# First attention of a gated block: a second, key-major score product with turned row maxima, and one exponential per four heads

### What does this kernel compute?

```python
x = x + tanh(g_xattn[0]) * L0_xattn(layernorm(x), ctx, mask, ...)   # 8 heads of 8 in 4 patches
x = x + tanh(g_ffn[0])   * L0_ffn(layernorm(x), w, ...)             # fp8-rounded product
x = x + tanh(g_xattn[1]) * L1_xattn(layernorm(x), ctx, ...)         # 32 heads, 8 kv heads
x = x + tanh(g_ffn[1])   * L1_ffn(layernorm(x), A, B, Wr, br)       # 8 low-rank experts

# L0_xattn, W = 128 columns a patch, dh = 8
q, k = Wq @ qp + bq, Wk @ qp + bk;  val = Wv @ vp + bv
scores = einsum('bhdi,bhdj->bhij', qh, kh) / sqrt(dh)
scores = where(mask > 0, scores, -1e9)
o = gelu(einsum('bhij,bhdj->bhdi', softmax(scores), vh))
out = (Wo @ o + bo) * mask

# L0_ffn: the weight and the input are divided by their scales, clipped to 448 and rounded to fp8,
# multiplied, and the product is rounded in the same way
```

### What does the change do?

The 128 partitions now hold four slots of 32 rows, each with two heads (a row of the mask and two rows for the maxima beside them), and a unit is four heads of a patch. TensorE makes the scores query-major, VectorE takes the negated maxima (nmx), TensorE turns them by a matmul with the identity, VectorE adds them to the queries (qs), and TensorE makes the scores a second time, keys on the partitions, with the maxima taken off already. One exponential covers the unit's 512 columns. The value product takes its output as it is; a column of ones beside the values gives the sums, and outputs of 64 rows are transposed, divided by the sums and transposed back. The keys and queries of the first patch are made ahead of the others. GpSimd does the rounding of the first three weight chunks, and the product of the second attention's values moves behind that of y0. The second attention is the same but for its numbering.

```diff
...
+            def scores0(u):
+
+                w = u // 2
+                if w == 0:
+                    pe.wait_ge(S["k0"], TWO)
+                else:
+                    pe.wait_ge(S["k0_act"], min(w, 2) * TWO)
+                pe.wait_ge(S["q0"], min(w, 1) + 1)
+                if u >= PAIRS:
+                    pe.wait_ge(S["probs0"], u - PAIRS + 1)
+                for s in range(2):
+                    at = slot_at(u, s)
+                    mm(PAIR[u % PAIRS][:, s, 0:HALF].rearrange("p (a j) -> p a j", a=TWO), q0[at, w * P:(w + 1) * P],
+                       k0[at, w, :, :], start=True, stop=True).then_inc(S["scores0"], 1)
+
+            def add_max(u):
+
+                pe.wait_ge(S["nmx"], u + 1)
+                if u > 0:
+                    pe.wait_ge(S["qs"], u)
+                mm(A[half_at(u), 0:P], nmx[:, u, :], ident, start=True, stop=True)\
+                    .then_inc(S["mt_mm"], 1)
+
+            def flipped(u):
+
+                pe.wait_ge(S["qs"], u + 1)
+                w = u // 2
+                for two in range(TWO):
+                    for s in range(2):
+                        at = slot_at(u, s)
+                        last = mm(PAIR[u % PAIRS][:, s, two * P:(two + 1) * P], k0[at, w, two, :],
+                                  qs[at, w * P:(w + 1) * P], start=True, stop=True)
+                        if two == TWO - 1:
+                            last.then_inc(S["flipped"], 1)
+
+            def values0(w, two):
+
+                pe.wait_ge(S["probs0"], 2 * w + 2)
+                if w == 0 and two == 0:
+                    pe.wait_ge(S["v0"], 1)
+                if w > 0 and two == 0:
+                    pe.wait_ge(S["oraw"], w)
+                for half in range(2):
+                    u = 2 * w + half
+                    for s in range(2):
+                        last = mm(O0[w][slot_at(u, s), 0:P], v0[:, w, 2 * side(u) + s, two, :],
+                                  prob[:, u % P_BUFS, TWO * s + two, :], start=two == 0, stop=two == TWO - 1)
+                if two == TWO - 1:
+                    last.then_inc(S["pv0"], 1)
+
+            def last_values0(u):
+
+                w = u // 2
+                pe.wait_ge(S["probs0"], u + 1)
+                for two in range(TWO):
+                    for s in range(2):
+                        last = mm(O0[w][slot_at(u, s), 0:P], v0[:, w, 2 * side(u) + s, two, :],
+                                  prob[:, u % P_BUFS, TWO * s + two, :], start=two == 0, stop=two == TWO - 1)
+                if u % 2 == 1:
+                    last.then_inc(S["pv0"], 1)
+
+            def out0_flip(w):
+
+                if w < 2:
+                    pe.wait_ge(S["oraw"], w + 1)
+                else:
+                    pe.wait_ge(S["oraw_dve"], w - 1)
+                    pe.wait_ge(S["on0"], w)
+                pe.transpose(O0T[w], oraw[:, w, :], ident).then_inc(S["o0t_mm"], 1)
+
+            def out0_back(w):
+
+                pe.wait_ge(S["on0"], w + 1)
+                pe.transpose(ON0T[0:E0, w * P:(w + 1) * P], on0[:, w, :], ident).then_inc(S["on0t_mm"], 1)
...
+            for u in range(UNITS):
+                flipped(u)
+                if u == 0:
+                    keys0_mm(2)
+                if u == 1:
+                    pe.wait_ge(LD["ctxn"], 16)
+                    pe.wait_ge(S["k0_act"], 2 * TWO)
+                    for w in range(WIN):
+                        last = mm(V0P[:, w * E0:(w + 1) * E0], ctxn[:, w * P:(w + 1) * P], w0[:, WV0:WV0 + E0],
+                                  start=True, stop=True)
+                    last.then_inc(S["v0_mm"], 1)
+                if u == 4:
+                    pe.wait_ge(S["probs0"], 4)
+                    out0_flip(0)
+                if u + 2 < UNITS:
+                    scores0(u + 2)
+                if u == 6:
+                    pe.wait_ge(S["probs0"], 6)
+                    out0_flip(1)
+                if u + 1 < UNITS:
+                    add_max(u + 1)
+                if u >= 2:
+                    values0((u - 2) // 2, u % 2)
+            last_values0(UNITS - 2)
+            last_values0(UNITS - 1)
+            out0_flip(WIN - 2)
+            out0_flip(WIN - 1)
+            pe.wait_ge(LD["wkv1"], 16)
+            pe.wait_ge(LD["ctxt"], 16)
+            for w in range(WIN - 1):
+                out0_back(w)
+            keys1_mm(0)
+            out0_back(WIN - 1)
+            for c in range(1, NCH):
+                keys1_mm(c)
...
+            def probs0(u):
+                act.wait_ge(S["flipped"], 2 * (u + 1))
+                if u >= P_BUFS:
+                    act.wait_ge(S["pv0"], (u - P_BUFS) // 2 + 1)
+                act.activation(prob[:, u % P_BUFS, :, :].rearrange("p (s a) i -> p s (a i)", s=2),
+                               PAIR[u % PAIRS][:, :, 0:HALF], ACT.Exp, scale=SCALE0).then_inc(S["probs0"], 1)
+
+            def out0_copy(w):
+                act.wait_ge(S["pv0"], w + 1)
+                act.activation(oraw[:, w, :], O[:, 0:P], ACT.Copy).then_inc(S["oraw"], 1)
+
+            def keys0(n):
+
+                act.wait_ge(S["k0_mm"], n + 1)
+                windows = slice(1, 2) if n == 1 else slice(2, WIN)
+                cols = (windows.stop - windows.start) * P
+                for two in range(TWO):
+                    act.activation(k0[:, windows, two, :], K0P[n][:, 0:cols].rearrange("p (w j) -> p w j", j=P),
+                                   ACT.Identity, bias=cst[:, BK + two:BK + two + 1],
+                                   scale=cst[:, PICK + two:PICK + two + 1]).then_inc(S["k0_act"], 1)
+
+            def queries0(n):
+
+                act.wait_ge(S["q0_mm"], n + 1)
+                at = slice(0, P) if n == 0 else slice(P, DM)
+                act.activation(q0[:, at], Q0P[n][:, 0:at.stop - at.start], ACT.Identity, bias=cst[:, BQ:BQ + 1]).then_inc(S["q0"], 1)
...
+            queries0(0)
+            keys0(1)
+            queries0(1)
+            probs0(0)
+            keys0(2)
+            probs0(1)
+            weight_size(0)
...
+            def row_max0(u):
+                dve.wait_ge(S["scores0"], 2 * (u + 1))
+                dve.tensor_reduce(nmx[:, u, :].rearrange("p (s c) -> p s c", s=2)[:, :, MAX_ROW:MAX_ROW + TWO],
+                                  PAIR[u % PAIRS][:, :, 0:HALF].rearrange("p s (a j) -> p s a j", a=TWO), AX_X,
+                                  ALU.max, negate=True).then_inc(S["nmx"], 1)
+
+            def shifted_queries(u):
+                at = slice(u // 2 * P, (u // 2 + 1) * P)
+                dve.wait_ge(S["mt_mm"], u + 1)
+                dve.wait_ge(S["q0"], min(u // 2, 1) + 1)
+                dve.tensor_tensor(qs[half_at(u), at], A[half_at(u), 0:P], q0[half_at(u), at], ALU.add)\
+                    .then_inc(S["qs"], 1)
+
+            def out0_copy(w):
+                dve.wait_ge(S["pv0"], w + 1)
+                dve.tensor_copy(oraw[:, w, :], O0[w][:, 0:P]).then_inc(S["oraw_dve"], 1)
+
+            def out0_scale(w):
+                dve.wait_ge(S["o0t_mm"], w + 1)
+                heads = O0T[w].rearrange("p (h c) -> p h c", h=H0)
+                dve.reciprocal(rec0[:, w, :], heads[:, :, SUM_COL]).then_inc(S["rec0"], 1)
+                dve.wait_ge(S["rec0"], w + 1)
+                dve.tensor_tensor(on0[:, w, :].rearrange("p (h d) -> p h d", h=H0), heads[:, :, 0:DH0],
+                                  rec0[:, w, :].unsqueeze(2).to_broadcast([P, H0, DH0]), ALU.mult)\
+                    .then_inc(S["on0"], 1)
...
+            def weight_round(c):
+
+                dve.wait_ge(S["ws"], c + 1)
+                dve.wait_ge(S["wa"], c + 1)
+                dve.scalar_tensor_tensor(out=wt[:, c, :], in0=wa[:, c, :], scalar=FP8_FLOOR, in1=ws[:, c, :],
+                                         op0=ALU.max, op1=ALU.subtract).then_inc(S["wt"], 1)
+                dve.wait_ge(S["wt"], c + 1)
+                dve.scalar_tensor_tensor(out=wu[:, c, :], in0=wa[:, c, :], scalar=FP8_FLOOR, in1=wt[:, c, :],
+                                         op0=ALU.max, op1=ALU.subtract).then_inc(S["wu_dve"], 1)
...
+            for u in range(UNITS):
+                row_max0(u)
+                if u == 6:
+                    out0_scale(0)
+                shifted_queries(u)
+            out0_scale(1)
+            out0_copy(2)
+            out0_scale(2)
+            out0_copy(3)
+            out0_scale(3)
+            dve.tensor_copy(identb[:, :], ident).then_inc(S["identb"], 1)
...
+            weight_round(NCH - 1)
...
-                pool.tensor_scalar(ws[:, c, :], wf8[:, c, :], inv[:, 1:2], None, ALU.mult).then_inc(S["ws"], 1)
+                pool.tensor_scalar(ws[:, c, :], wf8[:, c, :], inv[:, 1:2], 1.0, ALU.mult, ALU.mult).then_inc(S["ws"], 1)
+
+            def weight_round(c):
+
+                pool.wait_ge(S["wa"], c + 1)
+                pool.tensor_scalar(wm[:, c, :], wa[:, c, :], SIZE_MAX, FP8_FLOOR, ALU.min, ALU.max).then_inc(S["wm"], 1)
+                pool.wait_ge(S["wm"], c + 1)
```

(170 more changed lines are left out.)

241 lines of the change are left out of this document (83 added, 158 removed).

### What does the profiler show before the change?

The page is one execution under the profiler, slowest core; times in us unless marked ns, Lnnn a source line. Parts: engine busy times, 40 slices in busy tenths (PEclk is TensorE's granted clock), DMA queues, the critical chain, the costliest instruction groups (busy, mean ns, idle before and its releaser), DMA issues.

```text
span 73.7 us, 1338 instructions; the slowest of 8 cores (73.0 to 73.7 us)
## 1 busy us (share of the span) xinstructions
PE 62.2 (84%) x430; PEld 37.1 (50%) x430; DVE 52.0 (71%) x127; ACT 42.3 (57%) x173; POOL 29.8 (40%) x38
## 2 busy tenths in 40 slices
PE   5999797398998578999499899999799998998450
PEld 2334465374765336643175289776465553446120
DVE  0079977977999489999949973656899884064440
ACT  0610249999989995983339321399999910112300
POOL 6230049999455799507100020006959730002000
PEclk9999999965899999999999999999999999999999
DMA  0958899999830000000000000000000000000004
GB/s 8 273 69 203 288 371 406 316 348 330 308 118 0 0 4 0 0 0 0 0 9 0 0 0 0 0 0 0 0 0 9 4 0 0 0 0 0 0 0 142
DMA packets 2312, 5.91 MB, mean 80 GB/s; under 512 B 385, under 2 KB 897, under 8 KB 2050
## 3 DMA queue, kind: packets, MB, share of 16 engines
q1 hardware_dynamic: 2016, 5.69, 24.4%
q10 hardware_dynamic: 290, 0.15, 0.7%
HBM read 5.57 MB, written 0.26 MB: 79 GB/s over the span
## 4 chain that ended last, share of the span: by engine, by line
PE 34%; DVE 21%; ACT 17%; DMA 12%; issue 7%; POOL 3%; SPq 1%; DVEq 1%; ACTq 0%
DMA wf<-in_wf 12%; ACT prob L445 11%; PE SC L218 7%; PE SC L305 5%; PE PT L235 4%; PE O L289 3%; ACT wa L468 3%; PE O L270 2%; DVE bn L557 2%; POOL rs L821 2%; DVE nmax L613 2%; DVE probt L624 2%; PE PT L427 2%; DVE wt L635 2%; PE A L270 2%
## 5 line engine op out<-in xcount | busy, mean ns | idle before, releaser
L445 ACT ACTIVATE prob<-SC,nmax 128x128 f32<-128x128 f32 x64 | 22.8, 422 | 2.8 <-DVE nmax L613 2.8
L826 POOL TENSOR_TENSOR prob<-prob,prec 128x512 f32<-128x512 f32 x14 | 14.7, 1059 | 10.8 <-DVE prec L618 10.8
L445 ACT ACTIVATION_READ_ACCUMULATOR prob<-SC,nmax 128x1 f32 x64 | 16.6, 263 | 0.0
L613 DVE TENSOR_REDUCE nmax<-SC 128x4 f32<-128x512 f32 x16 | 10.7, 678 | 2.7 <-PE SC L218 2.6
L821 POOL TENSOR_TENSOR rs<-ve,halfm 128x1 f32<-128x1 f32 x4 | 2.4, 604 | 20.0 <-DVE ve L561 20.0
L235 PE MATMUL PT<-w,prob 128*128 128x128 f32 x56 | 9.6, 300 | 0.9 <-POOL prob L826 0.7
L235 PEld LDWEIGHTS PT<-w,prob 128*128 128x128 f32 x56 | 6.5, 148 | 4.6 <-POOL prob L826 2.8
L843 POOL TENSOR_SCALAR ws<-wf,inv 128x512 f32<-128x512 f32 x4 | 6.5, 1633 | 4.8 <-DMA wf<-in_wf 4.8
L624 DVE COPY probt<-PT 128x512 f32<-128x512 f32 x11 | 7.4, 677 | 0.4 <-PE PT L235 0.2
L193 PE MATMUL SC<-warm_src 128*128 128x512 bf16 x20 | 6.9, 505 | 0.9 <-POOL warm_src L850 0.9
L218 PE MATMUL SC<-k,q 64*128 64x256 f32 x32 | 5.0, 436 | 2.3 <-ACT prob L445 1.8
(11 more groups left out here) (150 smaller groups left out, 105.9 us busy)
## 6 DMA issues: line engine op xcount, KB each, us to landing
wf<-in_wf SPq DMA_DIRECT2D x2, 512.0 KB, 9.1
wq<-in_wq SPq DMA_DIRECT2D x1, 1024.0 KB, 10.8
wo<-in_wo SPq DMA_DIRECT2D x1, 1024.0 KB, 12.6
wkv<-in_wkv SPq DMA_DIRECT2D x1, 512.0 KB, 10.5
wlow<-in_wlow SPq DMA_DIRECT2D x1, 272.0 KB, 12.6
x<-in_x SPq DMA_DIRECT2D x1, 256.0 KB, 2.8
ctxn<-in_ctxn SPq DMA_DIRECT2D x1, 256.0 KB, 9.1
ctxt<-in_ctxt SPq DMA_DIRECT2D x1, 256.0 KB, 10.7
```

What stands on the lines that cost most here:

```text
L445: last = act.activation(prob[:, n % P_BUFS, h, :], SC[n % S_BANKS][:, h * P:(h + 1) * P], ACT.Exp, bias=nmax[:, n, h:h + 1], accum_out=psu ...
L613: dve.tensor_reduce(nmax[:, n, :], SC[n % S_BANKS][:, :].rearrange("p (h j) -> p h j", h=BH), AX_X, ALU.max, negate=True).then_inc(S["nmax ...
L826: pool.tensor_tensor(at, at, prec[:, n, :].unsqueeze(2).to_broadcast([P, BH, P]), ALU.mult)\
```

### What were the times without the change?

| what | value |
|---|---|
| median time (3 runs) | 77.34 us |
| the profiled execution's own time | 75.56 us |
| its span (slowest core, 73.0 to 73.7 over the cores) | 73.7 us |
| busy PE / PEld / DVE / ACT / POOL | 62.2 / 37.1 / 52.0 / 42.3 / 29.8 us |
| ScalarE busy from 12 to 20 us | 8.00 us |
| TensorE's granted clock, 16 to 20 us | 0.65 of full speed |
| ScalarE `wa`, 128x512, mean of 4 | 0.75 us |
| VectorE row maximum of a bank in 10 to 31 us, mean of 8 | 0.676 us |

### Did it help?

The kernel now needs 21.2% more time.

The changed kernel takes 91.96 us (median of 4 runs, 91.71 to 92.2) against 76.73 us (75.88 to 77.52) measured for the kernel before in the same rounds: a ratio of 1.2116, interval 1.2012 to 1.2221. Slower by a fifth. Some executions of either kernel are slow ones, with the cores of one die behind the others or the whole over 1.5% above the fastest, and the ratios leave these out (here 92.09 against 76.01 us) while the medians count all.

The account below looks back on a forecast made before the run. GpSimd's rounding of three weight chunks was to bound the stage: last scale near 28 us, two VectorE steps, y0 near 29.2 to 29.5 instead of 30.5, little changed behind, 1 to 2 us gained: 75.8 us, range 73.6 to 77.6.

Parts of the forecast that it names:

- the price of one attention unit: First attention: turned maximum, add and second score product included, a unit of four heads takes 1.4 to 1.7 us, starting near 10 us.
- its own way to a slower kernel: GpSimd rounding: f32 scale and clamp 1.63 us each, chunk 6.3, y0 near 34, kernel about 81 us; slower by over 2%: 0.17.
- the result handed over near 26: End of the first attention: with its new tail it could hand over its result near 26 us.
- What ended the stage before: Before y0: VectorE takes y0 at 30.54 us only after weight steps that waited for the last scaled chunk until 29.93 us.
- GpSimd's share: Rounding of three weight chunks on GpSimd (scale, clamp, two subtractions, clip): 4.8 us a chunk, about 5.0 with waits.
- the feared 1.63 us each: GpSimd rounding in the slower case: scale and clamp in f32 each take the old scale's 1.63 us, a chunk 6.3 us.
- the prediction's sum: End of GpSimd's last scale: 13.1 + 4.1 + 2 x 5.0 + 0.9, near 28 us.
- the sum itself: Start of y0: last scale near 28 us, then two VectorE steps of 0.65 to 0.9 us, giving 29.2 to 29.5.
- GpSimd thus eats most of the attention's gain: Up to y0: attention ready near 26 us, but GpSimd's rounding lets y0 start only near 29.2 to 29.5 instead of 30.5.
- The wide exponential: ScalarE in the first attention: one 128x512 exponential per unit, estimated at 0.75 us, about 6 us for eight.

### Why was the prediction wrong?

The prediction was 75.8 us and the kernel took 91.96. It foresaw a gain of 1 to 2 us on the ground that ScalarE's load falls and that GpSimd's weight rounding takes over the end of the stage.

**The step that failed** is the price of one attention unit (four heads of one patch): "with what TensorE and VectorE needed per bank before, I estimate a unit at 1.4 to 1.7 us". It took TensorE's durations from a kernel that kept the full clock for all but a few us, did not add up TensorE's steps in series, and put the clock at nothing: its own way to a slower kernel ran over GpSimd. On the slowest core the second score product of the first unit starts at 12.37 us and that of the last at 35.84, so a unit took 23.47 / 7 = 3.35 us.

**The main cause** of the slowdown is TensorE's clock: on the slowest core it fell from 2.4 to 1.2 GHz at about 8 us and stayed there until 48 us, through the whole first attention and the products behind it, while TensorE was busy 3.2 to 4.0 of every 4 us. With six dense 128-row matmuls added per unit the kernel was faster, 85.27 us, and from 16 us on all eight cores had the full clock; with the same six on 32 rows it was 94.76 us, and its slowest traced core was still at the half clock at 48 us. With nothing added and only the two score products widened from 32 to 128 rows (which leaves the maxima out, so the attention gives other values) it took 85.12 us and the clock was back by 12 us. So in this attention the clock came back with matmuls that load all 128 rows, and busy time did not bring it back. It is a strong tendency and not a rule: in the changed kernel itself 2 of 32 core spans over four executions are 75.0 and 75.2 us, and these cores, which had fallen at 15.7 us, had the clock back near 19 us with only narrow matmuls in between; with the six matmuls on 32 rows 2 of 16 spans are 77.7 and 77.8 us, the others 83.4 and more. Why they did and the others did not is open, and so is the part that few columns play, which no run varied. The Trainium skill, TensorE: Matmul & The Clock Gate, section "Part 1: The HAM clock gate", has the clock follow how busy TensorE has lately been. The busy time that the traces give does not bear that out: at 4.00 us busy of 4 the granted clock was 0.50.

**What the half clock cost.** One core kept the full clock through the attention when the changed kernel got back the 13 dense matmuls that the old one has ahead of its first real work, and nothing else. It can be laid beside the slowest cores before and after (start of y0, the VectorE step that ends the first attention; start of the second statistics, behind the feed-forward product; span; us):

| core | y0 | second statistics | span |
|---|---|---|---|
| before, slowest | 30.54 | 41.92 | 73.7 |
| change, full clock | 30.82 | 42.45 | 74.2 |
| change, slowest | 44.27 | 58.23 | 90.0 |

The second statistics before, and y0 of the changed kernel on the core with the full clock and on the slowest:

```profile
41.92 0.71 DVE bn L557
```

```profile
30.82 0.87 DVE L819 SCALAR_TENSOR_TENSOR y<-PAIR,cst,maskb 128x256 f32<-128x256 f32 x2
```

```profile
44.27 0.48 DVE L819 SCALAR_TENSOR_TENSOR y<-PAIR,cst,maskb 128x256 f32<-128x256 f32 x1 [1.43 <-PE PAIR L449]
```

Of the 16.3 us of span, 13.7 come up to y0 and 2.6 between y0 and the second statistics, where the queue of TensorE (the product for y0 2.00 us, the values' product moved behind it 2.00, the weight mean 4.29) now ends last. Behind that nothing differs. At the full clock the change costs 0.5 us beside the slowest core before, and 0.5 to 1.2 beside all eight (73.0 to 73.7): some 15.8 of the 16.3 us are the clock. These are single cores, of different executions.

**The shorter lead-in**, 9 dense matmuls in front where there were 13, was not mentioned in the prediction. Alone it explains some 5 us (87.08 us with the 13 put back, the fall then coming at 15 us and not at 8), and in the kernel before it costs 3.1% (78.5 us). In the profiled execution the clock there is back by about 20 us on every core and later falls last 7 us at most; the old kernel's transposes of 128x128 are the full-array work that the change removed. That last link is argued from what the change removes, not tried by itself.

**The unit was also too low at the full clock.** On the core with the full clock the first unit's second score product starts at 10.45 us and the last at 24.81, so a unit is 2.05 us, not 1.4 to 1.7. Its chain of waits:

```profile
10.45 0.46 PE PAIR L244 x8
...
13.63 1.03 PE O L419 x8
...
23.10 0.71 PE PAIR L244 x8
23.81 0.26 PE PAIR L282
24.07 0.36 PE A L234 x2
...
24.81 0.71 PE PAIR L244 x8
...
29.12 0.69 ACT g L616
...
29.86 1.13 PE PAIR L449 x4
...
32.07 3.44 PE PAIR L458 x8
...
42.45 0.70 DVE bn L675
```

L244 is the second score product, L234 the turning of the maxima, L282 a transpose of the outputs, L419 the product of the values, g the gelu, L449 the product for y0, L458 a weight mean for the second attention. TensorE does score, turn, score again and values in series, and the early units also carry the later keys and the product of the values (1.03 us in this chain). The attention's gelu starts at 29.12 us, where the prediction had the result handed over near 26 and the kernel before had the gelu at 28.54, so the exponentials saved on ScalarE only moved the bound to TensorE. On this core the kernel is no faster than before even with the clock held.

**What ended the stage before** was read too narrowly. The prediction says that VectorE's weight steps waited for the last scaled chunk until 29.93 us and so held up y0. In the trace of the kernel before the last scale was done at 27.87 us, VectorE spent the time up to 29.93 on a rounding step of its own, and the attention's product for y0 ended at 30.43, 0.1 us before y0:

```profile
26.04 1.83 POOL L843 TENSOR_SCALAR ws<-wf,inv 128x512 f32<-128x512 f32 x1
...
29.03 0.98 DVE L630 SCALAR_TENSOR_TENSOR wu<-wa,wt 128x512 bf16<-128x512 f32 x1
...
29.40 1.03 PE L352 MATMUL SC<-g,wo 128*128 128x256 f32 x4
```

So both paths ended together, and y0 could come more than 0.1 us earlier only if both did.

**GpSimd's share held in size, and at the full clock in role.** A chunk was put at 4.8 us and took 4.4: scale and clamp cost 0.69 and 0.61 us, so the feared 1.63 us each did not come, and the two subtractions 1.26 us each, not 1.08. On the core with the full clock the last scale ends at 29.36 us, where the prediction's sum gives 28.1, because the first sizes came from ScalarE at 14.91 us and not at 13.1, while a chunk with its waits took 4.8 us and not 5.0. VectorE's last two rounding steps, 0.69 us each, then lead straight into y0:

```profile
30.22 0.69 DVE L762 SCALAR_TENSOR_TENSOR wu<-wa,wt 128x512 bf16<-128x512 f32 x1
...
30.82 0.87 DVE L819 SCALAR_TENSOR_TENSOR y<-PAIR,cst,maskb 128x256 f32<-128x256 f32 x2
```

With two steps of 0.65 to 0.9 us the sum itself gives 29.4 to 29.9 for y0, not 29.2 to 29.5, and the 0.65 stands in none of the rows it names. "GpSimd thus eats most of the attention's gain" was wrong: there was no gain to eat. The wide exponential was put at 0.75 us and took 0.60.

### What carries over to other kernels?

Before trading full-array matmuls for narrow ones (few rows or few columns), look at the granted clock of the stretch and ask what full-array work will be left in it: here TensorE stayed at 1.2 GHz for 40 us on the slowest core while over 80% busy, and wide score products of the same count made the kernel 7 us faster. Price TensorE's stretch at both clocks when the change takes its dense work away, and look at every core, since 75.0 and 90.0 us stood side by side in one execution. Where one engine is relieved by adding steps to another, count the other's steps in series first. And where two paths end within 0.1 us of each other, as before this change, a gain needs both to end earlier.

### What did the runs show of the hardware?

- A full TensorE can stay at the half clock: 4.00 us busy of 4, stretch after stretch, at 0.50. When matmuls loading 128 rows were mixed in it rose on all eight cores by 16 us; with as many on 32 rows it stayed at 0.50 on the slowest core until past 48 us.
- Whether a core falls is not settled by the program: with the 13 dense matmuls back in front of the changed kernel, one core of the profiled execution kept the clock (74.2 us) and seven lost it (82.6 to 84.9). Nor is how long: with the change as it is, cores 0 and 2 both fell near 15.7 us at the same place, and one was back at 19.1 us, the other at about 43.
- The recorded clock can be wrong: with a record of 1.000 core 4's turning of the maxima took 448 ns, as at the half clock, against 317 ns on a core that had the full clock most of the time and 298 on one that had it throughout the attention. Durations of one instruction across cores settle it.
- On GpSimd, the f32 scale of 128x512 with one operation took 1.63 us before, and 0.69 us with a second, idle one after the change. That VectorE's load beside it also changed was not separated.
